# Layer 1 of an attention kernel: key features on two halves of the array's rows, and another order for the second half of the projections

## The chip, the core and the metric

The kernel runs on one core of a Trainium2 chip. The metric is the device time of one execution in microseconds (us). Times come from three runs; the profile is of one further execution. TensorE multiplies, VectorE (DVE) and ScalarE (ACT) work on what it leaves in the eight banks of PSUM, GpSimd (POOL) and SyncE (SP) issue the transfers here.

## What is computed

Eight images of 256 channels and 1024 tokens pass two layers. Layer 0 normalises by groups, makes q, k and v, and does softmax attention with eight heads of 32 channels. Layer 1 normalises each token and does attention by features; then a router with eight experts follows, whose expert products are added to the tokens. The change lies in layer 1's attention:

```python
qkv = jnp.einsum('bnd,ed->bne', x, Wqkv)
q, k, v = jnp.split(qkv, 3, axis=-1)
q_prime = jnp.exp(jnp.einsum('bhnd,fd->bhnf', q * scale, proj))   # 128 features per head
k_prime = jnp.exp(jnp.einsum('bhnd,fd->bhnf', k, proj))
k_sum = k_prime.sum(axis=2)
context = jnp.einsum('bhmf,bhmd->bhfd', k_prime, v)
out = jnp.einsum('bhnf,bhfd->bhnd', q_prime, context) * D_inv[..., None]   # D = q_prime . k_sum
```

## The kernel before

Every engine has its own queue of instructions, written by hand; semaphores order them. An image goes through `back`, in which layer 0's softmax, layer 1 and the first stage of the next image (`front_tile`, `front_v`, `front_end`) stand in one order for each engine. Operands of precise products are split into a rounded high part and a low rest (`hi`, `lo`, `xn_hi`, `xn_lo`, `pk_hi`, `pk_lo`), and a product is made of three matmuls.

Layer 1 works by two halves of 512 tokens. For the second half TensorE's order is: the transposes of the normalised tokens into banks 0 and 1 (`norm_to_channels`, L534); a wait for `xn_act` and `xn_dve`, that is for ScalarE's rounding (L818) and VectorE's rest (L1166) of the second half; the v projections of pairs 0 and 1 (L386; a pair is two tiles of 128 tokens, pairs 0 and 1 are the first half's tokens) into banks 0 and 1; the four projection tiles of keys and queries (L378) in the order key 0, key 1, query 0, query 1 into banks 2, 3, 6, 7, each rounded by ScalarE (`round_half`, L823) and split by VectorE (`split_half`, L1172); then v pairs 2 and 3 into banks 4 and 5. Between them stand two small matmuls for the next image's group statistics (`group_means`, `group_variances`).

Then come the key features. For each of eight token tiles, `key_features(tt)` multiplies the keys of four heads at a time (128 rows) by a block-diagonal matrix `pk` (128 rows, 4 x 128 columns, one block of 32 rows for each head): two groups of heads, three matmuls of 512 columns each (L615), into banks 0 and 1 or 2 and 3. ScalarE takes the exponential of both banks (L850) into `probs`, VectorE sums it over the tiles (L1203, L1206), and `context(tt)` multiplies it with v on four groups of 32 array columns (L623). The loop runs features of tile tt + 2 behind the context of tile tt. Into the same stage fall ScalarE's rounding (L770) and VectorE's rest (L1050) of the next image's input.

SP's `stack` copies each query tile, 12 DMAs of 128 KB, into the layout that the query features (L648) read: query tile 0 (j = 2), then query tile 1 (j = 3). It waits for the tile's split, counted in the order of the splits; TensorE waits for the DMAs behind the last context. The query features alternate with `front_tile` of the next image.

Of the kernel before, what the change touches and what calls it, by code (L numbers as in the profile page):

```python
# [27 lines left out]
P = 128  # L28
# [3 lines left out]
TT = T // P  # L32
H, D = 8, 32
G = P // D
HG = H // G
NF = 128
E = 8
CAP = T // E
SEG = P // E
SL = N // SEG  # L40
# [15 lines left out]
RING = 6  # L56
# [10 lines left out]
MAIN_STEPS = 40  # L67
GN_STEPS = 14
WO_BANKS = 4, 6, 5, 7


def sums_past(n):
# [36 lines left out]
def images(nc, x, consts, gn_w, gn_b, w0, b0_qk, b0_v, wp, bp, w1, wo, bo, proj4, gate_w, t3, ln2, gates):  # L109
    with ExitStack() as ctx:  # L110
# [205 lines left out]
        @block.sync  # L316
        def _(sp):
            for dst, src in ((cst[:], consts[:, 0:IMAGE_CONSTS]), (gnw_sb[:], gn_w), (gnb_sb[:], gn_b),
                             (w0_in, w0.rearrange("(k p) o -> p k o", p=P)), (b0_sb[:], b0_qk)):
                sp.dma_start(dst, src).then_inc(consts_in, 16)  # L320
            sp.wait_ge(gates_padded, 1)
            for dst, src in ((bv_sb[:], b0_v), (wp_sb[:], wp.rearrange("(k p) o -> p k o", p=P)), (bp_sb[:], bp),
                             (pj, proj4), (w1_in, w1.rearrange("(k p) o -> p k o", p=P)),
                             (wo_sb[:], wo.rearrange("(k p) o -> p k o", p=P)), (bo_sb[:], bo),
                             (gw_sb[:, :, 0:E], gate_w.rearrange("(k p) o -> p k o", p=P))):
                sp.dma_start(dst, src).then_inc(weights_in, 16)
            sp.wait_ge(ones_row, 1)

            def stack(it, layer, j):

                kind, g = TILES[layer][j]
                dst, src = (k_st, (hi, lo, hi)) if kind == "k" else (q_st, (hi, hi, lo))

                sp.wait_ge(qk_split[layer], it * 8 + 4 + j + 1 if layer else it * 8 + 2 * j + 2)
                for i in range(G):
                    for r in range(3):
                        sp.dma_start(dst[D * r:D * r + D, G * g + i, :].bitcast(F32),
                                     src[r][D * i:D * i + D, j, :].bitcast(F32)).then_inc(stacked[layer][j], 16)

            def front(ia):  # L340
                for j in range(2 * HG):
                    stack(ia, 0, j)

            def back(it, ahead):
                for j in (2, 3):
                    stack(it, 1, j)
                if ahead:
                    stack(it + 1, 0, 0)

                    sp.wait_ge(qf_mm, it * 2 * H + 2 * H)  # L350
                    sp.sem_inc(q_stack_free, 1)
                    for j in (1, 2, 3):
                        stack(it + 1, 0, j)
                sp.wait_ge(t3_done, it * 4 + 4)
                sp.dma_start(t3_rows[bass.ds(it, 1)].rearrange("o p t c -> p (o t) c"), t_tok[:]).then_inc(stored, 16)
                sp.wait_ge(ln_done[1], it + 1)
                sp.wait_ge(ln_act, it + 1)
                sp.dma_start(ln2_rows[bass.ds(it, 1)].rearrange("o p t c -> p (o t) c"), ln_tok).then_inc(stored, 16)
                sp.wait_ge(gate_done, it + 2)
                sp.dma_start(gates[:, bass.ds(it * TT * E, TT * E)], g_sb[:]).then_inc(stored, 16)  # L360

            over_images(sp, front, back)

            sp.wait_ge(stored, (B + 1) * STORES)

        @block.tensor
        def _(pe):
# [176 lines left out]
            def back(it, ahead):  # L544
# [44 lines left out]
                    project_tile(1, bank, j, 0, it * 4 + 2 if j == 0 else None)  # L589
                norm_to_channels(it, 1)  # L590
                pe.wait_ge(t_tok_done, it * 4 + 4)
                pe.wait_ge(xn_act, it * 4 + 4)
                pe.wait_ge(xn_dve, it * 4 + 4)
                for pair in (0, 1):
                    project_v(1, pair, pair)
                for j, bank in enumerate((2, 3, 6, 7)):
                    if j >= 2:
                        pe.wait_ge(qk_split[1], it * 8 + j - 1)
                    project_tile(1, bank, j, 1)
                    if ahead and j == 1:  # L600
                        pe.wait_ge(v_done[1], it * 4 + 2)
                        group_means(it + 1)
                pe.wait_ge(qk_split[1], it * 8 + 4)
                project_v(1, 4, 2)
                if ahead:
                    group_variances(it + 1)
                project_v(1, 5, 3)


                def key_features(tt):  # L610
                    if tt >= 2:
                        pe.wait_ge(kf_done, it * TT + tt - 1)
                    for g in range(HG):
                        for i, (left, right) in enumerate(((hi, pk_hi), (lo, pk_hi), (hi, pk_lo))):
                            mm = pe.matmul(ps[:, 2 * (tt % 2) + g, :], left[:, g, tt * P:tt * P + P], right[:, :],  # L615
                                           start=i == 0, stop=i == 2)
                    mm.then_inc(kf_mm, 1)

                def context(tt):
                    pe.wait_ge(kf_done, it * TT + tt + 1)  # L620
                    for h in range(H):
                        j = h % G
                        mm = pe.matmul(ps[D * j:D * j + D, 4 + h // G, 0:NF], v_sb[:, tt, D * h:D * h + D],  # L623
                                       probs[:, tt % RING, h * NF:h * NF + NF], start=tt == 0, stop=tt == TT - 1,
                                       tile_position=(0, D * j))
                    mm.then_inc(ctx_mm, 1)

# [36 lines left out]
                for u in range(UNITS):  # L664
                    for half in range(2):
                        query_features(G * u + 2 * half)
                        query_features(G * u + 2 * half + 1)
                        if ahead:
                            front_tile(it + 1, u, half)
                        if u and half == 0:  # L670
                            attend(u - 1)
                        if u == half == 0:

                            pe.wait_ge(ctx_copied, it + 1)
                            for g in range(HG):
                                pe.transpose(ps[:, 7, g * P:g * P + P], ctx_sb[:, g, :], ident)
                            pe.wait_ge(f_sum_done, it * (TT - 1) + TT - 1)
                            for h in range(H):
                                mm = pe.matmul(ps[:, 7, (HG * G + h) * D:(HG * G + h) * D + D],
                                               f_sum[:, h * NF:h * NF + NF], ones[:, 0:D], start=True, stop=True)  # L680
                            mm.then_inc(ctx_t_mm, 1)
                    if u == 0:
                        pe.wait_ge(ctx_ready, it + 1)
# [43 lines left out]
        def _(act):  # L727
# [59 lines left out]
            def back(it, ahead):  # L787
# [30 lines left out]
                        act.activation(xn_hi[:, kc, half * HALF:half * HALF + HALF], ps[:, kc, :],  # L818
                                       ACT.Copy).then_inc(xn_act, 1)

                def round_half(j, half, bank):
                    act.wait_ge(qk_mm[1], it * 8 + 4 * half + j + 1)
                    act.activation(hi[:, j, half * HALF:half * HALF + HALF], ps[:, bank, :], ACT.Copy).then_inc(qk_hi[1], 1)  # L823

                take_tokens(0, (2, 3))
                ln_rstd(0, 0, TT // 2)
                take_norm(0)
                take_tokens(1, (2, 3))
                round_half(0, 0, 6)
                ln_rstd(1, TT // 2, TT // 2)  # L830
                for j, bank in ((1, 7), (2, 4), (3, 5)):
                    round_half(j, 0, bank)
                take_norm(1)
                for pair in (0, 1):
                    take_v(it, 1, pair, pair)
                for j, bank in enumerate((2, 3, 6, 7)):
                    round_half(j, 1, bank)
                take_v(it, 1, 4, 2)
                if ahead:
                    group_rstd(it + 1)  # L840
                take_v(it, 1, 5, 3)
                for tt in range(TT):
                    act.wait_ge(kf_mm, it * TT + tt + 1)
                    if ahead and RING - KC <= tt < RING:
# [57 lines left out]
        def _(dve):  # L902
# [213 lines left out]
            def back(it, ahead):  # L1116
# [49 lines left out]
                        dve.tensor_tensor(xn_lo[:, kc, cols], ps[:, kc, :], xn_hi[:, kc, cols].bitcast(F32),  # L1166
                                          ALU.subtract).then_inc(xn_dve, 1)

                def split_half(j, half, bank):
                    dve.wait_ge(qk_hi[1], it * 8 + 4 * half + j + 1)  # L1170
                    cols = slice(half * HALF, half * HALF + HALF)
                    dve.tensor_tensor(lo[:, j, cols], ps[:, bank, :], hi[:, j, cols].bitcast(F32),  # L1172
                                      ALU.subtract).then_inc(qk_split[1], 1)
# [6 lines left out]
                    residual(1, o, 4 + o)  # L1180
                take_norm(0)
                half_statistics(1)
                split_half(0, 0, 6)
                half_norm(1)
                for j, bank in ((1, 7), (2, 4), (3, 5)):
                    split_half(j, 0, bank)
                take_norm(1)
                if ahead:
                    group_statistics(it + 1)
                for j, bank in enumerate((2, 3, 6, 7)):  # L1190
                    split_half(j, 1, bank)
                    if ahead and j == 2:
                        group_distances(it + 1)
                if ahead:
                    group_variances(it + 1)
# [425 lines left out]
```

## Time and profile before

| | |
|---|---|
| three runs | 1728.39 to 1735.35 us, median 1733.91 us |
| the profiled execution | 1733.32 us, its span 1731.6 us |
| TensorE busy | 1430.5 us, 83% of the span |
| VectorE, ScalarE busy | 1193.7 us (69%), 930.7 us (54%) |
| key feature matmuls (L615) | 384, eight images x 8 tiles x 6 |

Busy time of TensorE counts any time in which a matmul is under way; matmuls overlap, so their mean durations exceed their spacing, which is read from their starts. An engine's idle time in front of an instruction is put down to what released it.

### The profile page before, as it was taken

What the parts mean: (1) busy time and instruction counts of PE and PEld (TensorE: products, weight loads), DVE (VectorE), ACT (ScalarE), POOL (GpSimd) and SP (SyncE); (2) the same over time, 40 slices, a digit from 0 to 9 for tenths busy, and PEclk for the clock granted to TensorE, in tenths of its full rate; (3) what the DMA queues carried; (4) which work ended last, traced back from release to release, by engine and by line L of the source; (5) the groups of instructions that cost most, each with busy time, mean ns of one, the idle gap of its engine ahead of it and who ended that gap; (6) DMA issues with size and microseconds to landing.
All of it is one profiled execution on the core that took longest, in us unless ns stands there. A gap on an engine that the chain in (4) does not pass through costs nothing. (4 is left out here: it accounts for less than half of the span.)

```text
span 1731.6 us, 25454 instructions
## 1 busy us (share of the span) xinstructions
PE 1430.5 (83%) x8772; PEld 807.5 (47%) x8772; DVE 1193.7 (69%) x1970; ACT 930.7 (54%) x1234; POOL 60.0 (3%) x61
## 2 busy tenths in 40 slices
PE   4898999899989898989999998989899988411145
PEld 3336643565346533753366336643565355211124
DVE  4697669856995598657976697669756973577612
ACT  3673658466855585557646774668366844100002
POOL 1000000000000000000000000000000000000330
PEclk9899999999999999999999999999999998655557
DMA  5402450047004600371035302450047003300339
GB/s 139 117 1 62 104 155 2 26 109 186 1 25 103 170 24 25 74 165 58 2 97 119 104 1 70 103 148 1 29 106 185 1 1 74 114 0 0 132 55 359
DMA packets 62255, 140.54 MB, mean 81 GB/s; under 512 B 12816, under 2 KB 33040, under 8 KB 62096
## 3 DMA queue, kind: packets, MB, share of 16 engines
q1 hardware_dynamic: 52624, 106.88, 24.6%
q0 software_dynamic: 9472, 31.72, 5.7%
q8 instruction: 77, 1.26, 0.3%
q14 instruction: 82, 0.67, 0.1%
HBM read 35.80 MB, written 27.00 MB: 36 GB/s over the span
## 5 line engine op out<-in xcount | busy, mean ns | idle before, releaser
L799 ACT ACTIVATE probs<-ps 128x1024 f32<-128x1024 f32 x512 | 490.5, 1035 | 100.3 <-PE ps L478 88.6
L1138 DVE TENSOR_TENSOR dacc<-dacc,probs 128x1024 f32<-128x1024 f32 x320 | 368.7, 1218 | 0.6 <-ACT probs L799 0.6
L478 PE MATMUL ps<-q_st,k_st 97*128 97x512 f32 x1024 | 325.1, 440 | 21.5 <-DMA q_st<-probs 16.3
L478 PEld LDWEIGHTS ps<-q_st,k_st 97*128 97x128 f32 x1024 | 178.4, 195 | 256.3 <-ACT probs L799 182.0
L510 PE MATMUL ps<-probs,v_sb 128*32 128x512 f32 x2048 | 276.7, 612 | 0.0
L1107 DVE RECIPROCAL rec<-ps 128x512 f32<-128x512 f32 x32 | 107.4, 3358 | 54.3 <-PE ps L492 54.3
L1457 ACT ACTIVATE t_out<-rps 128x512 f32<-128x512 f32 x16 | 8.9, 595 | 219.5 <-PE rps L1445 194.5
L1135 DVE TENSOR_TENSOR dacc<-probs 128x1024 f32<-128x1024 f32 x64 | 73.8, 1195 | 40.7 <-ACT probs L799 28.9
L850 ACT ACTIVATE probs<-ps 128x1024 f32<-128x1024 f32 x64 | 65.6, 1025 | 59.1 <-PE ps L615 59.1
L510 PEld LDWEIGHTS ps<-probs,v_sb 128*32 128x32 f32 x2048 | 44.4, 109 | 102.9 <-issue 78.0
L378 PE MATMUL ps<-xn_hi,w_hi 128*128 128x512 f32 x256 | 82.6, 404 | 8.8 <-DVE xn_lo L1050 8.3
L752 ACT ACTIVATE v_sb<-ps 128x512 f32<-128x512 f32 x64 | 37.2, 592 | 96.8 <-PE ps L386 96.8
L516 PE MATMUL ps<-h_sb,wp_sb 128*128 128x512 f32 x128 | 68.1, 670 | 18.5 <-DVE h_sb L1114 18.5
L872 ACT ACTIVATE probs<-ps 128x512 f32<-128x512 f32 x128 | 69.0, 595 | 23.7 <-PE ps L648 23.5
L1206 DVE TENSOR_TENSOR dacc<-dacc,probs 128x1024 f32<-128x1024 f32 x48 | 58.7, 1223 | 31.4 <-ACT probs L850 31.4
L378 PE MATMUL ps<-xn_hi,w_lo 128*128 128x512 f32 x256 | 80.1, 394 | 0.0
L378 PE MATMUL ps<-xn_lo,w_hi 128*128 128x512 f32 x256 | 79.5, 392 | 0.0
L985 DVE SCALAR_TENSOR_TENSOR lo<-ps,b_sb,hi 128x512 fp32r<-128x512 f32 x64 | 47.8, 747 | 40.5 <-ACT hi L741 40.5
L1172 DVE TENSOR_TENSOR lo<-ps,hi 128x512 fp32r<-128x512 f32 x64 | 42.7, 688 | 40.6 <-ACT hi L823 40.6
L386 PE MATMUL ps<-w_hi,xn_hi 128*128 128x256 f32 x256 | 57.1, 306 | 15.9 <-DVE xn_lo L1166 15.9
L658 PE MATMUL ps<-probs 128*32 128x512 f32 x512 | 65.9, 635 | 4.2 <-ACT probs L872 4.2
L615 PE MATMUL ps<-pk_hi,hi 128*128 128x512 f32 x128 | 56.5, 441 | 5.9 <-issue 5.1
(212 smaller groups left out, 2092.3 us busy)
## 6 DMA issues: line engine op xcount, KB each, us to landing
q_st<-hi SPq DMA_DIRECT2D x256, 128.0 KB, 2.4
k_st<-hi SPq DMA_DIRECT2D x128, 128.0 KB, 2.3
q_st<-lo SPq DMA_DIRECT2D x128, 128.0 KB, 2.4
probs<-in_x POOLq DMA_DIRECT2D x8, 1024.0 KB, 5.4
k_st<-lo SPq DMA_DIRECT2D x64, 128.0 KB, 2.3
t_sb<-in_x POOLq DMA_DIRECT2D x8, 1024.0 KB, 5.2
t_rows<-t_tok SPq DMA_DIRECT2D x8, 1024.0 KB, 6.0
ln_rows<-t_sb SPq DMA_DIRECT2D x8, 1024.0 KB, 7.1
```

Source lines behind the costliest of these rows:

```text
L378: mm = pe.matmul(ps[:, bank, :], a[:, kc, j * P:j * P + P], b[:, kc, half * HALF:half * HALF + HALF], start=i == 0, stop=i == 3 * KC - 1)
L478: mm = pe.matmul(ps[:, 2 * (n % BANKS) + i, :], k_st[0:STACK + 1, h, kt * P:kt * P + P], q_st[0:STACK + 1, h, half * HALF:half * HALF + HA ...
L510: mm = pe.matmul(ps[D * j:D * j + D, 6, :], v_sb[:, kt, D * h:D * h + D], exponentials(j), start=kt == 0, stop=kt == TT - 1, tile_position ...
L516: mm = pe.matmul(ps[:, bank, :], wp_sb[:, kc, o * P:o * P + P], h_sb[:, kc, half * HALF:half * HALF + HALF], start=kc == 0, stop=kc == KC - 1)
L658: mm = pe.matmul(ps[D * j:D * j + D, bank + u % 2, :], ctx_t[:, k, D * j:D * j + D], probs[:, Q_SLOT + n // 2 % Q_RING, n % 2 * HALF:n % 2 ...
L799: act.activation(probs[:, n % RING, :], two_banks(2 * (n % BANKS)), ACT.Exp, scale=QK_SCALE).then_inc(exp_done, 1)
L850: act.activation(probs[:, tt % RING, :], two_banks(2 * (tt % 2)), ACT.Exp).then_inc(kf_done, 1)
L872: act.activation(probs[:, Q_SLOT + n // 2 % Q_RING, n % 2 * HALF:n % 2 * HALF + HALF], ps[:, n % 2, :], ACT.Exp, scale=PERF_SCALE).then_in ...
L1107: main.add(dve.reciprocal(rec[:], ps[:, 7, :]))
L1135: ins = dve.tensor_tensor(acc, probs[:, (n - 2) % RING, :], probs[:, n % RING, :], ALU.add)
L1138: ins = dve.tensor_tensor(acc, acc, probs[:, n % RING, :], ALU.add)
L1206: ins = dve.tensor_tensor(f_sum, f_sum, probs[:, tt % RING, :], ALU.add)
```

## The change

Two things change. First, TensorE's order in the second half: v pairs 0 and 1 go into banks 2 and 3, directly behind the transposes and ahead of the wait for `xn_act` and `xn_dve`; the tiles follow in the order query 0, query 1, key 0, key 1 in banks 6, 7, 4, 5; v pairs 2 and 3 go into banks 0 and 2. ScalarE, VectorE and SP count accordingly. Second, each of the 512-column matmuls of `key_features` becomes two of 256 columns, one on rows 0 to 63 (the first two heads of the group) and one on rows 64 to 127, each into a bank of its own. The features of the heads lie in another order in `probs`, which `feature_at` gives.

```diff
+PAIRS = 2
+ROWS = P // PAIRS
+SECOND_HALF = (2, 6), (3, 7), (0, 4), (1, 5)
+SECOND_ORDER = {j: n for n, (j, _) in enumerate(SECOND_HALF)}
+
+def feature_at(h):
+    g, pair, i = h // G, h % G // 2, h % 2
+    return (pair * HG * 2 + g * 2 + i) * NF
...
-                sp.wait_ge(qk_split[layer], it * 8 + 4 + j + 1 if layer else it * 8 + 2 * j + 2)
+                sp.wait_ge(qk_split[layer], it * 8 + 4 + SECOND_ORDER[j] + 1 if layer else it * 8 + 2 * j + 2)
...
                 pe.wait_ge(t_tok_done, it * 4 + 4)
+                for pair in (0, 1):
+                    project_v(1, 2 + pair, pair)
                 pe.wait_ge(xn_act, it * 4 + 4)
                 pe.wait_ge(xn_dve, it * 4 + 4)
-                for pair in (0, 1):
-                    project_v(1, pair, pair)
-                for j, bank in enumerate((2, 3, 6, 7)):
-                    if j >= 2:
-                        pe.wait_ge(qk_split[1], it * 8 + j - 1)
+                for n, (j, bank) in enumerate(SECOND_HALF):
+                    pe.wait_ge(qk_split[1], it * 8 + n + 1)
                     project_tile(1, bank, j, 1)
-                    if ahead and j == 1:
-                        pe.wait_ge(v_done[1], it * 4 + 2)
+                    if ahead and n == 1:
                         group_means(it + 1)
-                pe.wait_ge(qk_split[1], it * 8 + 4)
-                project_v(1, 4, 2)
+                project_v(1, 0, 2)
                 if ahead:
                     group_variances(it + 1)
-                project_v(1, 5, 3)
+                pe.wait_ge(v_done[1], it * 4 + 1)
+                project_v(1, 2, 3)
...
                         for i, (left, right) in enumerate(((hi, pk_hi), (lo, pk_hi), (hi, pk_lo))):
-                            mm = pe.matmul(ps[:, 2 * (tt % 2) + g, :], left[:, g, tt * P:tt * P + P], right[:, :],
-                                           start=i == 0, stop=i == 2)
+                            for pair in range(PAIRS):
+                                rows = slice(ROWS * pair, ROWS * pair + ROWS)
+                                mm = pe.matmul(ps[:, 2 * (tt % 2) + pair, 2 * NF * g:2 * NF * g + 2 * NF],
+                                               left[rows, g, tt * P:tt * P + P],
+                                               right[rows, 2 * NF * pair:2 * NF * pair + 2 * NF],
+                                               start=i == 0, stop=i == 2)
...
-                    take_v(it, 1, pair, pair)
-                for j, bank in enumerate((2, 3, 6, 7)):
-                    round_half(j, 1, bank)
-                take_v(it, 1, 4, 2)
+                    take_v(it, 1, 2 + pair, pair)
+                for n, (j, bank) in enumerate(SECOND_HALF):
+                    round_half(4 + n, j, 1, bank)
+                take_v(it, 1, 0, 2)
...
-                for j, bank in enumerate((2, 3, 6, 7)):
-                    split_half(j, 1, bank)
-                    if ahead and j == 2:
+                for n, (j, bank) in enumerate(SECOND_HALF):
+                    split_half(4 + n, j, 1, bank)
+                    if ahead and n == 2:
                         group_distances(it + 1)
```

## Rows read from the trace of the kernel before

**Rows 1.** The page, parts 1 and 2: busy shares; granted clock in 40 slices

```profile
PE 1430.5 (83%) x8772; PEld 807.5 (47%) x8772; DVE 1193.7 (69%) x1970; ACT 930.7 (54%) x1234; POOL 60.0 (3%) x61
...
PEclk9899999999999999999999999999999998655557
```

**Rows 2.** Windows, second image: stretch, length, busy PE, PEld, DVE, ACT, POOL; clock, DMA

```profile
334.02:336.01 1.99, 0.00 (x1) 0.03 (x1) 1.99 (x5) 0.69 (x2) 0.00 (x0) 1.00 0.00 0
...
348.87:366.06 17.19, 16.65 (x160) 11.08 (x161) 10.86 (x10) 10.09 (x10) 0.00 (x0) 1.00 0.66 150
366.06:392.94 26.88, 26.48 (x162) 15.59 (x162) 15.42 (x24) 18.81 (x32) 0.00 (x0) 1.00 0.35 79
```

**Rows 3.** Groups by line and shape: busy us, mean ns | idle before, releaser

```profile
L386 PE MATMUL ps<-w_hi,xn_hi 128*128 128x256 f32 x256 | 57.1, 306 | 15.9 <-DVE xn_lo L1166 15.9
...
L615 PE MATMUL ps<-pk_hi,hi 128*128 128x512 f32 x128 | 56.5, 441 | 5.9 <-issue 5.1 <-ACT v_sb L752 0.8
...
L386 PEld LDWEIGHTS ps<-w_hi,xn_hi 128*128 128x128 f32 x256 | 42.1, 198 | 24.4 <-issue 23.4
...
L623 PE MATMUL ps<-probs,v_sb 128*32 128x128 f32 x1024 | 41.2, 279 | 4.3 <-ACT probs L850 4.3
...
L623 PEld LDWEIGHTS ps<-probs,v_sb 128*32 128x32 f32 x1024 | 24.1, 109 | 26.9 <-issue 17.5 <-ACT probs L850 9.4
```

**Rows 4.** Timeline of TensorE, second image: start us, length us, instructions [idle before]

```profile
332.93 1.09 PE L534 MATMUL ps<-cst,dacc 128*128 128x128 f32 x8
336.01 0.47 PE L386 MATMUL ps<-w_hi,xn_hi 128*128 128x256 f32 x2 [1.99 <-DVE xn_lo L1166]
336.32 0.40 PE L386 MATMUL ps<-w_lo,xn_hi 128*128 128x256 f32 x2
336.56 0.40 PE L386 MATMUL ps<-w_hi,xn_lo 128*128 128x256 f32 x2
...
338.96 0.63 PE L378 MATMUL ps<-xn_hi,w_hi 128*128 128x512 f32 x2
...
348.87 0.47 PE L615 MATMUL ps<-pk_hi,hi 128*128 128x512 f32 x1 [0.73 <-issue]
```

**Rows 5.** Timeline of VectorE, second image: group statistics, first split

```profile
335.78 2.46 DVE L994 BATCH_NORM_STATS2 st<-probs 128x6 f32<-128x512 f32 x4
...
341.18 0.69 DVE L1172 TENSOR_TENSOR lo<-ps,hi 128x512 fp32r<-128x512 f32 x1 [2.54 <-ACT hi L823]
```

**Rows 6.** Timeline of SP's queue: first and last of 24 issues; their landing

```profile
344.86 1.18 SPq L337 DMA_DIRECT2D q_st<-hi  x2
...
360.38 0.59 SPq L337 DMA_DIRECT2D q_st<-lo  x1
...
DMA to landing us min/median/max: 2.2/2.4/3.2
```

**Rows 7.** Timeline of TensorE: features and contexts; last context; first query features

```profile
351.52 0.39 PE L615 MATMUL ps<-pk_lo,hi 128*128 128x512 f32 x1
351.84 0.64 PE L623 MATMUL ps<-probs,v_sb 128*32 128x128 f32 x16
352.41 0.50 PE L615 MATMUL ps<-pk_hi,hi 128*128 128x512 f32 x1
352.75 0.40 PE L615 MATMUL ps<-pk_hi,lo 128*128 128x512 f32 x1
...
354.01 0.65 PE L623 MATMUL ps<-probs,v_sb 128*32 128x128 f32 x16
...
366.06 0.64 PE L623 MATMUL ps<-probs,v_sb 128*32 128x128 f32 x16 [0.54 <-ACT probs L850]
366.63 0.73 PE L648 MATMUL ps<-q_st,pst_q 96*128 96x512 f32 x2
```

**Rows 8.** Timeline of ScalarE: second exponential, rounding of the next image

```profile
351.95 1.02 ACT L850 ACTIVATE probs<-ps 128x1024 f32<-128x1024 f32 x1 [0.37 <-PE ps L615]
352.87 1.05 ACT L770 ACTIVATE xn_hi<-probs 128x1024 fp32r<-128x1024 f32 x1
```

**Rows 9.** Windows, L386 on TensorE alone, first image: busy, granted clock

```profile
153.66:158.10 4.44, 4.44 (x24) 0.62 0.00 0
```

More of the change, by code:

```diff
@@ L623, in context @@
                         mm = pe.matmul(ps[D * j:D * j + D, 4 + h // G, 0:NF], v_sb[:, tt, D * h:D * h + D],
-                                       probs[:, tt % RING, h * NF:h * NF + NF], start=tt == 0, stop=tt == TT - 1,
+                                       probs[:, tt % RING, feature_at(h):feature_at(h) + NF], start=tt == 0, stop=tt == TT - 1,
                                        tile_position=(0, D * j))
@@ L679, in back @@
                                 mm = pe.matmul(ps[:, 7, (HG * G + h) * D:(HG * G + h) * D + D],
-                                               f_sum[:, h * NF:h * NF + NF], ones[:, 0:D], start=True, stop=True)
+                                               f_sum[:, feature_at(h):feature_at(h) + NF], ones[:, 0:D], start=True, stop=True)
                             mm.then_inc(ctx_t_mm, 1)
@@ L819, in take_norm, with round_half @@
                                        ACT.Copy).then_inc(xn_act, 1)
-                def round_half(j, half, bank):
-                    act.wait_ge(qk_mm[1], it * 8 + 4 * half + j + 1)
+                def round_half(n, j, half, bank):
+                    act.wait_ge(qk_mm[1], it * 8 + n + 1)
                     act.activation(hi[:, j, half * HALF:half * HALF + HALF], ps[:, bank, :], ACT.Copy).then_inc(qk_hi[1], 1)
@@ L828, in back @@
                 take_tokens(1, (2, 3))
-                round_half(0, 0, 6)
+                round_half(0, 0, 0, 6)
                 ln_rstd(1, TT // 2, TT // 2)
                 for j, bank in ((1, 7), (2, 4), (3, 5)):
-                    round_half(j, 0, bank)
+                    round_half(j, j, 0, bank)
                 take_norm(1)
                 for pair in (0, 1):
-                    take_v(it, 1, pair, pair)
-                for j, bank in enumerate((2, 3, 6, 7)):
-                    round_half(j, 1, bank)
-                take_v(it, 1, 4, 2)
+                    take_v(it, 1, 2 + pair, pair)
+                for n, (j, bank) in enumerate(SECOND_HALF):
+                    round_half(4 + n, j, 1, bank)
+                take_v(it, 1, 0, 2)
                 if ahead:
                     group_rstd(it + 1)
-                take_v(it, 1, 5, 3)
+                take_v(it, 1, 2, 3)
                 for tt in range(TT):
@@ L1167, in take_norm, with split_half @@
                                           ALU.subtract).then_inc(xn_dve, 1)
-                def split_half(j, half, bank):
-                    dve.wait_ge(qk_hi[1], it * 8 + 4 * half + j + 1)
+                def split_half(n, j, half, bank):
+                    dve.wait_ge(qk_hi[1], it * 8 + n + 1)
                     cols = slice(half * HALF, half * HALF + HALF)
@@ L1182, in back @@
                 half_statistics(1)
-                split_half(0, 0, 6)
+                split_half(0, 0, 0, 6)
                 half_norm(1)
                 for j, bank in ((1, 7), (2, 4), (3, 5)):
-                    split_half(j, 0, bank)
+                    split_half(j, j, 0, bank)
                 take_norm(1)
```

## Prediction, made before the changed kernel was run

> **What bounds the kernel now.** I read the page's busy shares first, then windows over the second image, then the order of instructions of each engine inside the two stages that the change touches; the other seven images repeat these stages (the key feature stage takes 17.19 us in each of the eight). TensorE is busy 83% of the span, VectorE 69%, and the granted clock is at its upper level nearly everywhere until the routing at the end, where it falls [rows 1]. In layer 1 TensorE is the engine that the others wait for: in the key feature stage it is busy 16.65 of 17.19 us, in the stage behind it 26.48 of 26.88, while ScalarE and VectorE have room in both [rows 2]. So time is saved here only by giving TensorE less to do or by closing a hole in its queue. The windows show one hole: from 334.02 to 336.01 it does nothing while VectorE is busy all the time [rows 2]. The grouped lines name it: the v projections of L386 stand idle 15.9 us in all behind VectorE's xn_lo of L1166, which is 1.99 us in each of eight images [rows 3, 4].
>
> The rest of the kernel hangs on TensorE's queue in the order in which it is written: the layer 0 tiles of the next image, the copies of v, the queries' DMAs and the next scores all start from something that TensorE or its consumers finished shortly before. A gain in these two stages should therefore move everything behind it, and I count it in full for all eight images. The routing that follows the images is not touched.
>
> **Part 1: the order of the second half.** The transposes of L534 start at 332.93 and are done at 334.02; the first v matmul waits for xn_lo until 336.01, runs with its 23 companions to 338.96, and the first tile of the second half starts there [rows 4]. The two v pairs multiply tokens 0 to 511 only, and those are ready before the first-half tiles run. In the new order they wait for the token copies alone, which lie before the transposes, and write banks 2 and 3, which the same copies free. So they start at 334.0 and end at 334.0 + 2.95 = about 336.95, one microsecond behind the xn_lo that the tiles need. The first tile starts at 336.95 in place of 338.96: 2.0 us for each image, 8 x 1.99 = 15.9 us. Cover and its end: if the v pairs took less than 1.99 us the hole would come back; they take 2.95.
>
> What could take the place of this wait? ScalarE's two roundings of xn still stand ahead of its copies of v. VectorE comes from xn_lo to the statistics of the next image, 2.46 us from 335.78, with two short steps behind them [rows 5]: free at about 338.6. Its first split came 341.18 - 338.96 = 2.2 us behind the start of the first tile [rows 4, 5]; now it is due at 336.95 + 2.2 = 339.2, so 0.6 us are to spare. The pairs' banks, group_means and group_variances keep their distance to the tiles, and I cost them at nothing: from the first tile to the first key feature I keep the 9.91 us that rows 4 show (338.96 to 348.87). The new waits are all for work that is over: the first-half splits, the copy of v pair 0, some 8 us old by then.
>
> SP: the 24 DMAs that stack the queries leave from 344.86 to 360.38, and each lands 2.4 us later [rows 6], at some 362.8. TensorE needs them at 366.63 [rows 7], so today 3.8 us are to spare. They start with the split of query tile 2, formerly third, now first: at 339.2 + 0.7 = 339.9, 5.0 us earlier. They then land by 357.8.
>
> **Part 2: key features by halves of 64 rows.** The right-hand factor is block-diagonal, and the change drops its zero blocks: 6 matmuls of 512 columns per token tile become 12 of 256 columns on 64 rows. The column count, 3072, stays; the gain is there only if the two halves run side by side. Today the spacing is 1.40 / 6 = 0.233 us; with the switches from and to the four-column-group matmuls of L623, one tile takes 354.01 - 352.41 = 1.60 us for the features and 352.41 - 351.84 = 0.57 us for the context, 2.17 together [rows 7].
>
> The trace of before has no matmul on 64 rows, so I bound the pace. One end: 256-column matmuls on 128 rows follow each other at 0.12 us, each with its own 128-column weight load (336.32 to 336.56 for two) [rows 4]. Twelve in a row at that pace make 12 x 0.12 = 1.44 us, with the switches about 1.6: no gain and no loss. The other end: pairs run wholly side by side, 6 x 0.12 = 0.72. For this end speak the L623 matmuls, which sit on four column groups: 1024 of them at 279 ns are 286 us of work in 41.2 us of busy time, and their weight loads, 109 ns each, 112 us in 24.1 us [rows 3]. Loads and matmuls of different groups do overlap here, five and seven deep, whereas the 128-column loads of L386 (198 ns x 256 = 50.7 us in 42.1 us) hardly do [rows 3]. That is the nearest row for independent parts of the array, and I take full overlap.
>
> The Trainium skill has a rule for it in "TensorEngine Tiling (Array Packing)", section Tiling Modes: separate tiles of the array load weights and multiply at the same time, and two tiles of 64 rows are among the modes. By that rule the features of a tile cost the 0.72 above; the column groups of rows 3 agree with it, and for rows no run shows it yet. Its page "TensorE: Matmul & The Clock Gate", section "LDWEIGHTS (loading the stationary operand)", speaks against the change: a load's time goes by its columns, 128 / 1.2 ns = 107 ns as an estimate, and rows do not matter, so twelve loads in place of six would cost 1.28 us if they went one behind the other. The trace agrees on the columns (198 ns for 128, 109 for 32 [rows 3]); that result is the first rival below.
>
> With full overlap a tile's features take 0.11 for the first load (0.34 - 0.233, as 352.41 to 352.75 shows), 5 x 0.12 to the last start, and 0.21 to the context (0.12 and the 0.09 of the switch, 351.52 to 351.84 against 0.233) [rows 7]: 0.92 us against 1.60, 0.68 saved, and a period of 1.49. Is TensorE still last? The exp starts 0.04 us after the last matmul's end and takes 1.02 (351.91 to 351.95) [rows 7, 8]; a 256-column matmul ends 0.28 after its start (two that start 0.12 apart last 0.40 [rows 4]), so the exp is over 1.4 us behind it, while TensorE is busy for 0.21 + 0.57 + 0.92 = 1.70 until it asks for that exp. TensorE stays last in the steady loop. At three places it does not. At the head, the first context waits for the first exp: 0.5 us. In the middle, ScalarE rounds the next image's xn behind exps 1 and 2 (351.95, 352.87, each 0.92 on) [rows 8], so exp 3 comes 4 x 0.93 = 3.7 us after exp 1 where TensorE would give it 3.0: some 0.25 us remain after TensorE's slack. At the end the last context waits for the last exp, now too (0.54) [rows 7], and a little longer, because the matmuls before it are shorter. Laid out matmul by matmul the stage goes from 17.19 to 12.5 us: 8 x 0.68 = 5.4, less 0.7 for these waits, 4.7 an image, 37.6 us in all. VectorE's nine passes in the stage (seven sums, two splits) at 1.13 us keep up with a stage of 12.5.
>
> Without part 1 this gain would meet the queries' DMAs: TensorE would ask for them at 366.6 - 4.7 = 361.9, and they land at 362.8. With part 1 it asks at 366.6 - 6.7 = 359.9 and they land at 357.8: 2.1 us are left, so I cost them at nothing.
>
> **Sum.** 15.9 + 37.6 = 53.5 us of the profiled span of 1731.6, which makes 1678.1; the run that it belongs to took 1.7 us more than its span, so 1679.8, say 1680. That run (1733.32) and the median (1733.91) differ by 0.6 us. In three of the eight images the v pairs behind the hole run at a granted clock of 0.62 (the lower of the two levels, 1.2 and 2.4 GHz, for most of it) and take 4.44 us in place of 2.95 [rows 9]. The fall comes just behind the idle 2 us. With the hole closed, up to 3 x 1.46 = 4.4 us more may go; as falls can also turn up elsewhere, I keep that for the range.
>
> **Rivals.** (a) The halves do not overlap, because twelve weight loads follow each other: part 2 gives nothing, part 1 stays: 1733.3 - 15.9 = 1717. For it: the load is as wide as before, and no 64-row matmul is in the trace. Against it: the overlapping loads of rows 3. A pace between 0.06 and 0.12 a matmul gives a time in between; at 0.09 part 2 gives half, 1698. (b) Slower: changing the row group leaves each weight load uncovered. In rows 7 that is what the first feature matmul behind the context pays, 352.75 - 352.41 = 0.34 against 0.233, 0.107 more. Paid on each of 12 matmuls the features cost 12 x (0.12 + 0.107) = 2.7 us a tile, 1.1 more than now; times 64 less 15.9 that is +56, 1789. It decides from a pace of 0.12 + 15.9 / 768 = 0.14 us a matmul. Against it: L386 covers its loads on one and the same row group. (c) The gain passes to a new wait: the queries' DMAs slow down or start late by the 2.1 us of slack and 2 us more, or the first split is held by VectorE; 2 us x 8 = 16 back: 1696. (d) The granted clock falls in the feature stage, because the array is filled by shorter bursts; at the lower level the features and contexts of a tile would cost about twice 1.49, which is 0.8 us over today: 64 x 0.8 - 15.9 = +35, 1769. Against it: L623 and L386 are bursts like these at a granted clock of 1.00 [rows 2].
>
> **How the numbers follow.** Forecast 1680: 0.62. Rival (a): 0.13 for no overlap, 0.10 for the paces between. (b) 0.06, (c) 0.06, (d) 0.03. The forecast's own range is 1672 to 1688, by the clock below and the waits above. To hold 8 in 10 it must reach the paces between, (c) and the near side of (a): 1672 to 1719. A change of under 0.5%, 8.7 us, is about what a measurement of this kernel can't tell from none. Faster by more: 0.62 + 0.10 + 0.06 (c) + 0.09 of (a), which lies at -0.9%, so 0.87; within 0.5%: 0.04, the rest of (a); slower: 0.09, (b) and (d).
>
> **What would show it.** Right: the v pairs start where the transposes end, with no idle time by xn_lo; the features of one token tile take near 0.9 us, two at a time; the stage takes 12.5 us; the query DMAs start near 5 us before they did, counted from the transposes, and TensorE does not wait for q_st. Wrong: features with a start-to-start of 0.12 us or more; idle time of the query features behind q_st; a first split held by the group statistics; a lower granted clock in the stage.

## The result and the profile after

The changed kernel takes 1676.89 us in the median of four runs (1672.99 to 1685.8), against 1734.63 for the kernel before: a ratio of 0.9682, 95% interval 0.9635 to 0.9728. The profiled execution took 1672.99 us with a span of 1671.3, which is 60.3 less than before; its rows are read against that span.

The page, parts 1 and 2, of the kernel after (busy shares, granted clock in 40 slices; before in rows 1): TensorE has 47 us less to do, and its share is 83% as before.

```profile
PE 1383.5 (83%) x9156; PEld 789.1 (47%) x9156; DVE 1193.4 (71%) x1970; ACT 928.8 (56%) x1234; POOL 59.8 (4%) x61
...
PEclk9899989998999999999999999999998999655557
```

Windows of the second image of the kernel after (columns as in rows 2): v pairs, key feature stage, the stage behind it. The feature stage is down from 17.19 to 12.33 us; the stage behind it is what it was.

```profile
326.15:329.11 2.96, 2.96 (x28) 2.96 (x26) 2.96 (x6) 1.53 (x3) 0.00 (x0) 1.00 0.00 0
339.03:351.36 12.33, 11.24 (x208) 8.72 (x208) 10.65 (x10) 9.76 (x10) 0.00 (x0) 1.00 0.71 161
351.36:378.26 26.90, 26.50 (x162) 15.59 (x162) 15.59 (x25) 18.81 (x32) 0.00 (x0) 1.00 0.35 78
```

Groups by line and shape, kernel after (L396 and L625 are L386 and L615 of before, L635 is L623; compare rows 3). The v projections no longer wait for anything. The feature matmuls are twice as many and shorter: the 256 of one of the three products, at 323 ns, are 82.7 us of work in 42.5 us of busy time, and so are their loads, 256 x 185 ns or 47.4 us in 25.0.

```profile
L396 PE MATMUL ps<-w_hi,xn_hi 128*128 128x256 f32 x256 | 55.5, 298 | 0.0
...
L625 PE MATMUL ps<-pk_hi,hi 64*128 64x256 f32 x256 | 42.5, 323 | 5.9 <-issue 5.1 <-ACT v_sb L764 0.8
...
L625 PEld LDWEIGHTS ps<-pk_hi,hi 64*128 64x128 f32 x256 | 25.0, 185 | 16.8 <-issue 16.8
```

TensorE's timeline, second image of the kernel after (start, length, idle time before). The v matmuls follow the transposes without a gap, even a little before the last one ends (rows 4 had 1.99 us there), and the first tile starts at 329.11. In the loop a tile's features take 342.59 - 341.69 = 0.90 us and features with context 343.16 - 341.69 = 1.47, against 1.60 and 2.17 in rows 7. TensorE waits for exponentials at the head (0.41) and at the end (0.55); the query features follow the last context at once.

```profile
325.31 1.09 PE L544 MATMUL ps<-cst,dacc 128*128 128x128 f32 x8
326.15 0.48 PE L396 MATMUL ps<-w_hi,xn_hi 128*128 128x256 f32 x2
...
329.11 0.63 PE L388 MATMUL ps<-xn_hi,w_hi 128*128 128x512 f32 x2
...
339.03 0.39 PE L625 MATMUL ps<-pk_hi,hi 64*128 64x256 f32 x2 [0.73 <-issue]
...
341.11 0.64 PE L635 MATMUL ps<-probs,v_sb 128*32 128x128 f32 x16 [0.41 <-ACT probs L862]
341.69 0.39 PE L625 MATMUL ps<-pk_hi,hi 64*128 64x256 f32 x2
341.91 0.28 PE L625 MATMUL ps<-pk_hi,lo 64*128 64x256 f32 x2
342.02 0.29 PE L625 MATMUL ps<-pk_lo,hi 64*128 64x256 f32 x2
...
342.59 0.64 PE L635 MATMUL ps<-probs,v_sb 128*32 128x128 f32 x16
343.16 0.39 PE L625 MATMUL ps<-pk_hi,hi 64*128 64x256 f32 x2
...
351.36 0.64 PE L635 MATMUL ps<-probs,v_sb 128*32 128x128 f32 x16 [0.55 <-ACT probs L862]
351.94 0.74 PE L660 MATMUL ps<-q_st,pst_q 96*128 96x512 f32 x2
```

SP's queue, second image of the kernel after (rows 6 before): the first of the 24 issues comes 332.05 - 326.40 = 5.65 us behind the end of the transposes, against 344.86 - 334.02 = 10.84.

```profile
332.05 1.18 SPq L347 DMA_DIRECT2D q_st<-hi  x2
...
347.48 1.64 SPq L347 DMA_DIRECT2D q_st<-lo  x1
...
DMA to landing us min/median/max: 2.3/2.4/3.5
```

The last one lands at 350.86, 3.4 us behind the start of its issue, and the query features start at 351.94.

**Where the 60.3 us come from**, by the starts of the instructions over all eight images, after less before: from the second transposes to the v pairs 3.08 to 0.85 us, 17.8 in all; the v pairs in three images 4.41 to 4.44 against 2.95, 4.4; the key feature stage 17.19 to 12.34 (12.12 in the last image), 39.0. These 61.2 us are the change. The last image's query features, from the first to the last, go from 22.67 to 16.92, 5.75 less, by the granted clock alone: windows of that stage, before and then after, show it at 0.70 and at 1.00.

```profile
1452.40:1475.10 22.70, 19.43 (x86) 7.46 (x82) 7.07 (x12) 10.51 (x19) 0.00 (x0) 0.70 0.00 1
```

```profile
1397.58:1414.50 16.92, 13.45 (x85) 5.82 (x82) 7.07 (x12) 10.20 (x19) 0.00 (x0) 1.00 0.00 1
```

This is luck of the profiled execution and no part of the change: the two other traces of the changed kernel have 16.94 us there and 22.71, the latter at 0.70 as before.

About as much, 6.8 us, is given back elsewhere: 1.9 in the softmax stages and 4.9 between the query features and the next image's scores. What takes it there is open.

### The profile page after: what moved, and what is told of

The parts are those of the page before. It is cut to its first block and busy times, and to the rows that moved or that the text cites. A ratio compares the mean times of both kernels' runs of the same rounds, so it can differ in the third digit from the quotient of the medians.

```text
span 1671.3 us, 26215 instructions
## 1 busy us (share of the span) xinstructions
PE 1383.5 (83%) x9156; PEld 789.1 (47%) x9156; DVE 1193.4 (71%) x1970; ACT 928.8 (56%) x1234; POOL 59.8 (4%) x61
## 5 line engine op out<-in xcount | busy, mean ns | idle before, releaser
L526 PE MATMUL ps<-h_sb,wp_sb 128*128 128x512 f32 x128 | 73.1, 712 | 18.5 <-DVE h_sb L1126 18.5
L835 ACT ACTIVATE hi<-ps 128x512 fp32r<-128x512 f32 x64 | 38.1, 596 | 42.6 <-PE ps L388 42.6
L804 ACT ACTIVATE h_sb<-ps 128x512 f32<-128x512 f32 x32 | 19.1, 598 | 75.3 <-PE ps L520 75.3
L708 PE MATMUL ps<-wo_sb,h_sb 128*128 128x256 f32 x256 | 57.8, 384 | 0.0
```

What stands on the lines that cost most here:

```text
L526: mm = pe.matmul(ps[:, bank, :], wp_sb[:, kc, o * P:o * P + P], h_sb[:, kc, half * HALF:half * HALF + HALF], start=kc == 0, stop=kc == KC - 1)
```

## The experiments

The question was whether the two reasons (a closed hole; two row groups side by side) carry the gain, and what the query DMAs have to do with it. The kernel before took 1734.6 to 1738.2 us in the median beside these runs.

**Part 1 alone.** The changed kernel with the features of the kernel before:

```diff
...
-                            for pair in range(PAIRS):
-                                rows = slice(ROWS * pair, ROWS * pair + ROWS)
...
+                            mm = pe.matmul(ps[:, 2 * (tt % 2) + g, :], left[:, g, tt * P:tt * P + P], right[:, :],
+                                           start=i == 0, stop=i == 2)
```

> Part 1 alone: the new order of the second half with the 512-column key features of the kernel before. Theory (the two parts are independent, and part 1 is the closed hole): the v pairs start where the transposes end, 2.2 us an image are gone (1.99 idle and 0.24 at the end of the last transpose, which the v pairs now overlap), 17.8 us in all, and up to 4.4 us where the v pairs had run at the lower clock: 1713 to 1717 us against 1734.6. The key feature stage keeps its 17.19 us, and the query DMAs land some 9 us before they are asked for. Rival (the hole is only moved, the first split or the key features wait for VectorE in its place): 1730 to 1735.

Measured: 1712.82 us, ratio 0.988 (0.9825 to 0.9935). The stage keeps its 17.19 us, the first tile starts 2.2 us sooner, the v pairs take 2.95 us in every image, and the DMAs land 6.5 to 7.7 us before the query features start, not the 9 expected, as TensorE asks 2.2 us sooner too. The theory holds, with the time at the lower edge of its range; VectorE did not take the hole's place.

**Part 2 alone.** The kernel before with the 64-row features:

```diff
...
-                            mm = pe.matmul(ps[:, 2 * (tt % 2) + g, :], left[:, g, tt * P:tt * P + P], right[:, :],
-                                           start=i == 0, stop=i == 2)
+                            for pair in range(PAIRS):
+                                rows = slice(ROWS * pair, ROWS * pair + ROWS)
...
```

> Part 2 alone: key features by halves of 64 rows in the order of the kernel before. Theory: the stage takes 12.3 us as with both parts, but TensorE then asks for the stacked queries 4.85 us earlier, and before they landed only 3.0 to 4.3 us ahead (3.9 in the mean): a wait of 0.5 to 1.8 us in front of the query features, 0.9 in the mean, 7 us in all: 1734.6 - 38.9 + 7.3 = 1703 us. Rival (the DMAs never bind, the queries need not come first): no wait there, 1696 us. The hole of 1.99 us in front of the v pairs is back in either case.

Measured: 1725.75 us in the median of ten runs (1712.11 to 1739.58), ratio 0.9947 (0.9919 to 0.9976). The stage takes 12.33 us as forecast, and the wait for the queries is there in all eight images; the waits of the profiled execution (who waited for what: us in total, times, longest):

```profile
PE ps L660 <- DMA q_st<-lo: 13.1, 8, 2.5
```

13.1 us in place of 7. The expectation counted to the last packet of the DMAs, which ends 0.5 to 2.0 us behind the last context, about as forecast; the landing as the profile has it comes 0.3 to 0.5 us later, and the query features start 0.13 us behind that. In the kernel before and in the changed one no such row exists. So the DMAs bind without part 1. The profiled execution is the fastest of the ten (1712.11); from its trace the others, some 14 us longer in the median, are not explained. All nine have a lower granted clock over the span (0.890 to 0.901, against 0.906), and a likely cause shows in the next run but one.

**The same matmuls on all rows.** Twelve of 256 columns as in the changed kernel, on 128 rows each, the zero blocks multiplied again:

```diff
-                                rows = slice(ROWS * pair, ROWS * pair + ROWS)
...
-                                               left[rows, g, tt * P:tt * P + P],
-                                               right[rows, 2 * NF * pair:2 * NF * pair + 2 * NF],
+                                               left[:, g, tt * P:tt * P + P],
+                                               right[:, 2 * NF * pair:2 * NF * pair + 2 * NF],
```

> The changed kernel with the 12 matmuls of 256 columns on all 128 rows instead of 64 each (the same products, the zero blocks are multiplied again). Theory (the gain of part 2 is two row groups working side by side): on the same rows matmuls follow each other at 0.12 us, a tile's features take 1.6 us again, the stage 17.2 us, the time is that of part 1 alone, 1713 to 1717 us. Rival (shorter matmuls or two banks written in turn pay by themselves): the stage takes 12.3 us, 1677 us.

Measured: 1716.79 us, ratio 0.9878 (0.9825 to 0.9931), the stage 17.19. Its timeline of TensorE in the second image, head of the stage: two matmuls every 0.24 us, where the changed kernel starts two every 0.12.

```profile
342.75 0.47 PE L624 MATMUL ps<-pk_hi,hi 128*128 128x256 f32 x2 [0.73 <-issue]
343.06 0.40 PE L624 MATMUL ps<-pk_hi,lo 128*128 128x256 f32 x2
343.30 0.40 PE L624 MATMUL ps<-pk_lo,hi 128*128 128x256 f32 x2
343.53 0.40 PE L624 MATMUL ps<-pk_hi,hi 128*128 128x256 f32 x2
```

The theory holds: neither shorter matmuls nor two banks in turn pay; the row groups do.

**Queries not first.** The changed kernel with the tiles in the order of before:

```diff
-SECOND_HALF = (2, 6), (3, 7), (0, 4), (1, 5)
+SECOND_HALF = (0, 6), (1, 7), (2, 4), (3, 5)
```

> The changed kernel with the tiles of the second half in the order of before (key 0, key 1, query 0, query 1), the v pairs still ahead of the wait and the 64-row features kept. Theory (the queries must come first, because part 2 brings TensorE to them sooner): SP starts two tiles later, 2.87 us, the DMAs land 0.5 to 1.9 us behind the last context, and by the part 2 run another 0.6 us pass until the query features start: a wait of 1.1 to 2.5 us an image, 14 us in all, 1691 us, or more where the wait lets the granted clock fall. Rival (early v pairs are enough, SP catches up): no wait, 1677 us.

Measured: 1708.94 us (1697.35 to 1714.89), ratio 0.9825 (0.977 to 0.9879). SP starts 2.96 us later, and TensorE waits in all images, 18.0 us (the same view):

```profile
PE ps L660 <- DMA q_st<-lo: 18.0, 8, 3.3
```

That is 4 us over the forecast 14; the rest comes behind the wait. The query stage, from the first to the last query features, in windows of the first, fifth and sixth image: the same work takes 22.24 us at a granted clock of 1.00 and 28 at 0.78, partly at the lower of its levels of 1.2 and 2.4 GHz. In the second and third image it takes 23.9 and 23.8 at 0.93. In the changed kernel all stages of images one to seven take 22.28 to 22.32.

```profile
178.00:200.24 22.24, 22.24 (x124) 13.61 (x124) 10.63 (x16) 16.14 (x28) 0.00 (x0) 1.00 0.32 72
895.60:923.62 28.02, 28.02 (x124) 18.32 (x124) 10.61 (x16) 16.14 (x28) 0.00 (x0) 0.78 0.25 57
1079.60:1107.78 28.18, 28.18 (x123) 18.37 (x124) 10.62 (x16) 16.14 (x28) 0.00 (x0) 0.78 0.25 57
```

So one line of order, moving the queries to the front, is worth 32 us here, though the hole in front of the v pairs stays closed. In the fifth and sixth image the longest waits (2.9 and 3.3 us idle) stand just in front. Over all traces the falls of this stage come with the wait, but its length alone does not decide them. Where the query features follow the last context at once (eight traces, 56 stages of images one to seven), every stage takes 22.28 to 22.32. Of the 14 stages behind a wait for q_st, here and in part 2 alone, six take 23.8 to 28.2; one of them, of 27.1 us in part 2 alone, stands behind a wait of 1.8, while stages behind 2.1 and 2.6 do not fall. That such falls also make the other executions of part 2 alone slower fits their lower clock, but they were not traced.

**Three by three, six by six.** The changed kernel with the row halves outside the three products, then outside the two groups of heads too:

```diff
-                        for i, (left, right) in enumerate(((hi, pk_hi), (lo, pk_hi), (hi, pk_lo))):
-                            for pair in range(PAIRS):
-                                rows = slice(ROWS * pair, ROWS * pair + ROWS)
+                        for pair in range(PAIRS):
+                            rows = slice(ROWS * pair, ROWS * pair + ROWS)
+                            for i, (left, right) in enumerate(((hi, pk_hi), (lo, pk_hi), (hi, pk_lo))):
```

> The changed kernel with the loop over the row halves outside the loop over the three products: three matmuls on rows 0 to 63, then three on rows 64 to 127, in place of one by one in turn. Theory (matmuls start in the order of the queue, and only neighbours on different rows overlap): of each three, two intervals of 0.12 stay bare, four blocks of 0.24 and the ends make 1.28 us for a tile's features in place of 0.92, the stage 15.0 us, some 1699 us. Rival (each half of the array runs its own queue, whatever the order): stage 12.3 us, 1677 us. Second rival (no overlap unless strictly in turn): 17.2 us, 1716 us.

Measured, one execution: 1675.85 us, stage 12.37. The theory of strict order fell; the rival held. Its timeline of TensorE in the second image shows the matmuls of the two halves (the same names) still starting by twos, although three of one half stand ahead of three of the other in the queue:

```profile
342.22 0.39 PE L625 MATMUL ps<-pk_hi,hi 64*128 64x256 f32 x2
342.44 0.29 PE L625 MATMUL ps<-pk_hi,lo 64*128 64x256 f32 x2
342.56 0.29 PE L625 MATMUL ps<-pk_lo,hi 64*128 64x256 f32 x2
```

Hence the second:

```diff
-                    for g in range(HG):
-                        for i, (left, right) in enumerate(((hi, pk_hi), (lo, pk_hi), (hi, pk_lo))):
-                            for pair in range(PAIRS):
-                                rows = slice(ROWS * pair, ROWS * pair + ROWS)
+                    for pair in range(PAIRS):
+                        rows = slice(ROWS * pair, ROWS * pair + ROWS)
+                        for g in range(HG):
+                            for i, (left, right) in enumerate(((hi, pk_hi), (lo, pk_hi), (hi, pk_lo))):
```

> As the run three by three, which took the time of the strict alternation: now six matmuls on rows 0 to 63, then six on rows 64 to 127. Theory (each row group takes its matmuls from the queue on its own): stage 12.4 us, 1676 us, the second group starting a little more behind the first. Rival (the queue looks only a few matmuls ahead): with three matmuls or fewer reachable the features take 1.3 us and more a tile, the stage 15 us, 1697 us.

Measured, one execution: 1691.88 us, stage 14.50. Its timeline of TensorE in the second image:

```profile
348.69 0.38 PE L625 MATMUL ps<-pk_hi,hi 64*128 64x256 f32 x1
348.91 0.28 PE L625 MATMUL ps<-pk_hi,lo 64*128 64x256 f32 x1
349.03 0.28 PE L625 MATMUL ps<-pk_lo,hi 64*128 64x256 f32 x1
349.04 0.39 PE L625 MATMUL ps<-pk_hi,hi 64*128 64x256 f32 x2
349.26 0.28 PE L625 MATMUL ps<-pk_hi,lo 64*128 64x256 f32 x2
349.38 0.28 PE L625 MATMUL ps<-pk_lo,hi 64*128 64x256 f32 x2
349.49 0.28 PE L625 MATMUL ps<-pk_hi,hi 64*128 64x256 f32 x1
349.62 0.28 PE L625 MATMUL ps<-pk_hi,lo 64*128 64x256 f32 x1
349.74 0.27 PE L625 MATMUL ps<-pk_lo,hi 64*128 64x256 f32 x1
349.94 0.65 PE L635 MATMUL ps<-probs,v_sb 128*32 128x128 f32 x16
```

At 349.04 the first matmul of the second half starts (pk_hi,hi; the 0.38 us that it alone lasts are those of a first one) while the fourth to sixth of the first half, ahead of it in the queue, are still to come. It passes three matmuls, not five, and the features take 1.25 us: the theory fell, and the rival was near with its 1.3. The first three also show that a matmul on 64 rows is no faster by itself: alone they follow each other at 0.12 us (348.91, 349.03), as on all rows.

**A version that beats both.** What the trace of the changed kernel still shows idle in the stage is filled: three pairs of feature banks, no wait for the last v copy ahead of the first features, and the next image's first tile ahead of the query features:

```diff
+KF_BANKS = 2, 0, 6
+STAT_BANK = 3
...
-                pe.wait_ge(v_done[1], it * 4 + 1)
-                project_v(1, 2, 3)
+                project_v(1, 1, 3)
...
-                    if tt >= 2:
-                        pe.wait_ge(kf_done, it * TT + tt - 1)
+                    if tt >= 3:
+                        pe.wait_ge(kf_done, it * TT + tt - 2)
...
-                pe.wait_ge(qk_split[1], it * 8 + 8)
-                pe.wait_ge(v_done[1], it * 4 + 4)
+                pe.wait_ge(v_done[1], it * 4 + 2)
                 if ahead:
                     pe.wait_ge(gn_v_ready, it + 2)
                 key_features(0)
+                pe.wait_ge(v_done[1], it * 4 + 4)
                 key_features(1)
+                pe.wait_ge(qk_split[1], it * 8 + 8)
+                key_features(2)
                 for tt in range(TT):
                     context(tt)
-                    if tt + 2 < TT:
-                        key_features(tt + 2)
+                    if tt + 3 < TT:
+                        key_features(tt + 3)
+                if ahead:
+                    front_tile(it + 1, 0, 0)
...
-                        if ahead:
+                        if ahead and u + half:
                             front_tile(it + 1, u, half)
```

> The changed kernel with what its trace shows idle in the stage filled: key features in three pairs of banks (2-3, 0-1, 6-7), so that features run three tiles ahead of the exponentials; the first tile's features no longer wait for the last copy of v (0.73 us before L625); the first layer 0 tile of the next image goes ahead of the query features, so that their DMAs get 1.4 us more. Theory: the start comes 0.85 us sooner, and the waits for exponentials at the head (0.41), in the middle (0.21) and at the end (0.55) go: 2.0 us an image, 16 us, 1661 us. Rival (VectorE becomes the bound: its nine passes in the stage take 10.3 us from the second exponential, and the copies of the context follow them): half of it comes back as a wait for the context's copy, 1669 us. Second rival (the query DMAs bind): up to 1 us an image, 1667 us.

Measured: 1666.41 us, ratio 0.96 (0.9558 to 0.9642), beside 1676.4 and 0.966 (0.9626 to 0.9695) of the changed kernel in the same rounds:

> The changed kernel once more, as the neighbour of the runs of this call. Every theory: 1677 us, ratio 0.968; the stage 12.34 us; no wait of the query features for q_st.

The stage takes 10.94 us and starts 0.80 us sooner, 2.2 us an image; part of it comes back as the first rival said. Behind the last contexts TensorE now waits for VectorE's copy of the context (the timeline of this version, second image; L694 is L676 of before):

```profile
350.87 0.63 PE L666 MATMUL ps<-q_st,pst_q 96*128 96x512 f32 x2
352.12 0.44 PE L694 MATMUL ps<-cst,h_sb 128*128 128x128 f32 x2 [0.62 <-DVE h_sb L1230]
```

The second rival shows too. The query features wait for q_st in the last image, where no tile of a next image goes ahead of them (2.3 us, and 2.0 in the repeated run below), and in the repeated run in three others too, by 0.2 to 0.8. Net 1.35 us an image, 10.8 in all, which the times bear out. Since the two intervals overlap, both were measured again:

> The changed kernel beside the three-buffer version, in more rounds: 1676 us, ratio 0.966.

> The version with three pairs of feature banks again, in more rounds. Its stages in the trace are 1.35 us an image shorter than those of the changed kernel, 11 us in all, so 1666 us, ratio 0.960. Rival: the difference of 10 us seen with three rounds is the granted clock of single runs, and both take 1672 us.

Measured: 1680.88 us, ratio 0.9682 (0.9656 to 0.9708), against 1668.47, ratio 0.9605 (0.9576 to 0.9635). The intervals are apart now: three buffers are some 0.8% faster than the changed kernel.

## Why the prediction was right, and where it missed

The forecast was 1680 by a sum of 53.5 us; the median fell by 57.7. That the two are so near is in part luck: the stages of the change gave 61.2, 7.7 more than the sum, and about as much was lost in stages where the prediction expected nothing (last point).

- **The hole.** Forecast 15.9 us, measured 17.8: the v pairs start in front of the transposes' end, which the sum left out (0.24 an image). VectorE's first split came at 331.33, 2.2 us behind the first tile, as forecast; the statistics left it 0.3 us, not 0.6.
- **The clock behind the hole.** The 4.4 us that the prediction kept for the range came in full: in the changed kernel and with part 1 alone the v pairs take 2.95 to 2.96 us in all eight images. In part 2 alone, with the hole back, two images have 4.44 and 4.07. Over all traces, the v pairs run at the lower clock in five of 16 images with the hole, and in none of 80 without it. The fall belongs to the hole.
- **64 rows.** Forecast 0.92 us a tile, 1.49 a period, 12.5 for the stage; measured 0.90, 1.47, 12.34. Full overlap was the end to take, and the overlapping column groups [rows 3] were the row that said so. The Trainium skill's rule that separate tiles load and multiply at the same time ("TensorEngine Tiling (Array Packing)", section Tiling Modes) holds on this trace for rows: two loads and two matmuls every 0.12 us. The prediction's 107 ns for a load of 128 columns is not what the trace has: 185 ns here, and 198 in rows 3, where 32 columns take 109, so the time does not go by the columns alone. Covered as it is, this cost nothing. The waits at the head (0.5 forecast, 0.41) and at the end (0.54, 0.55) were met too.
- **Rival (a)** did not apply. Its price of 1717 came out, 1716.79 in the all-rows run, in part by chance: the kernel before took 1736.62 beside that run, 3 us over the prediction's, and part 1 with the v pairs' clock is worth 22.2, not 15.9. (b) and (d) did not show: the pace is 0.06 a matmul and the granted clock in the stage 1.00.
- **The query DMAs: the step that missed.** "They land by 357.8, 2.1 us are left" took the second image and the median of 2.4 us from issue to landing for all. In the changed kernel the last transfer of that image lands 3.4 us behind its issue, and 1.1 us are left; over the eight images it is 0.5 to 2.0 us. No time was lost by it here. But the price without part 1, 0.9 us an image, was too low: the waits measure 1.0 to 2.5, 1.6 in the mean. Already in the kernel before, the landing lay between 2.6 and 4.0 us ahead of the query features, 3.6 in the mean, and the image that was read had 3.9; the time from the first issue to the last landing goes from 17.6 to 19.2 us there, 18.1 in the mean, and is 18.4 with part 2 alone. The two parts are not a sum: alone they bring 23.8 and 10.9 us beside 1736.62, together 57.7.
- **Counted in full for all images.** This failed too: of 61.2 us of stage time 6.8 came back in stages that the change does not touch. The span fell by 60.3 only because of the last image's clock (5.75), which is luck; without it, it would have been about 54.5.

## What to carry to other kernels

A contraction over 128 rows with a block-diagonal operand can run as two matmuls on the two halves of the rows into two banks: here that brought the features of a tile from 1.60 to 0.90 us, and the overlap of the column groups in the trace of before had been the hint. When a stage gets shorter, look at what was to land during it, in every image and not in one, and count up to the consumer's start: the same feature change was worth 10.9 us with late query DMAs and 36 with early ones (1712.82 to 1676.89). Work that needs only old data belongs in front of a wait and not behind it.

## What the runs showed of the hardware beyond that

TensorE does not start matmuls of different row groups strictly in the order of its queue. Written three by three, the two halves still started as pairs (stage 12.37 against 12.34); written six by six, the second half's first matmul passed the last three of the first half and no more (start at 349.04 beside the third, stage 14.50). The Trainium skill's "TensorE: Matmul & The Clock Gate", section Part 3: Packing small matmuls — row/col tiling, has matmuls starting and ending strictly in queue order; for row groups these runs show otherwise, and the measurement decides. The last matmul that a tile's features have in the queue, the one that raises the semaphore, still ended last of its tile in every trace here, six by six included.
